# Experts stage: GpSimd waits for the landed token rows at every eighth group of the scatter

## The diff under test

In each round, before the groups 8, 16 and 24, GpSimd waits until the semaphore `scattered` counts all scatters issued so far (16 for each). The scatters, their order and their data are the same.

```diff
+    BURST = 8
...
                 for n in range(NT):
+                    if n and n % BURST == 0:
+                        pool.wait_ge(scattered, 16 * (r * NT + n))
                     pool.indirect_dma_start(xs_d, bass.IndirectOffsetOnAxis(pos[:, r, n:n + 1], 0), h[:, n, :], None).then_inc(scattered, 16)
```

## The program it belongs to

```python
x = x + _L0_attn_ref(_layernorm(x), ...)
x = x + _L0_ffn_ref(_layernorm(x), ...)      # the experts
x = x + _L1_attn_ref(_layernorm(x), ...)
x = x + _L1_ffn_ref(_layernorm(x), ...)

def _L0_ffn_ref(...):
    scores = softmax(xt @ gate_w.T)
    _, idx = top_k(scores + gate_b, 2)
    comb = (weights[..., None] * one_hot(idx, 8)).sum(1)
    for each expert e:
        h = swiglu((xt @ w1 + b1) * (xt @ w3 + b3))
        acc = acc + comb[:, e, None] * (h @ w2 + b2)
    shared = swiglu((xt @ sw1 + sb1) * (xt @ sw3 + sb3)) @ sw2 + sb2
    return acc + shared
```

## The kernel as it stood

| what | before |
|---|---|
| time, median of 3 runs | 3874.39 us |
| profiled execution: its own time | 3876.61 us |
| profiled execution: span in the trace | 3874.8 us |
| mean granted TensorE clock (share of full speed) | 0.861 |
| TensorE busy | 3290.7 us (85%) |
| VectorE busy | 2310.6 us (60%) |
| ScalarE busy | 1364.4 us (35%) |
| GpSimd busy | 160.1 us (4%), 158 instructions |

### Its profile

The page is one execution under the profiler, slowest core; times in us unless marked ns, Lnnn a source line. Parts: engine busy times, 40 slices in busy tenths (PEclk is TensorE's granted clock), DMA queues, the critical chain, the costliest instruction groups (busy, mean ns, idle before and its releaser), DMA issues. The chain is left out here.

```text
span 3874.8 us, 52785 instructions
## 1 busy us (share of the span) xinstructions
PE 3290.7 (85%) x18826; PEld 2533.1 (65%) x18826; DVE 2310.6 (60%) x5801; ACT 1364.4 (35%) x2723; POOL 160.1 (4%) x158
## 2 busy tenths in 40 slices
PE   6999857888899999946898898989898989478877
PEld 3655533454899999913767676868686869345554
DVE  5455315554677777775585858586767673444442
ACT  2233212221344444413535343444444452123222
POOL 0000000006101001000000000000000000000000
PEclk8999968999999999967797979788888886678776
DMA  1000070003789888752101010110111000100000
GB/s 61 22 11 17 11 146 17 11 6 133 258 314 310 312 312 307 272 177 76 42 15 59 13 55 26 42 34 34 34 34 34 34 20 1 53 12 22 12 17 11
DMA packets 203842, 327.21 MB, mean 84 GB/s; under 512 B 37721, under 2 KB 157682, under 8 KB 202418
## 3 DMA queue, kind: packets, MB, share of 16 engines
q1 hardware_dynamic: 197090, 305.90, 24.0%
q0 software_dynamic: 6480, 17.77, 1.2%
HBM read 275.11 MB, written 48.50 MB: 84 GB/s over the span
## 5 line engine op out<-in xcount | busy, mean ns | idle before, releaser
L781 PE MATMUL ex_ps<-ex_xbT,ex_w 128*128 128x128 f32 x4544 | 533.0, 276 | 0.5 <-issue 0.5
L781 PEld LDWEIGHTS ex_ps<-ex_xbT,ex_w 128*128 128x128 f32 x4544 | 526.7, 193 | 4.5 <-issue 0.9
L910 ACT ACTIVATE ex_t<-ex_ps,ex_b 128x128 f32<-128x128 f32 x568 | 208.8, 368 | 349.3 <-PE ex_ps L781 334.4
L1392 PE MATMUL de_ps<-de_hT,de_w 128*128 128x512 f32 x640 | 305.7, 636 | 27.8 <-DMA de_w<-in_w_kqv_dram 13.5
L1392 PEld LDWEIGHTS de_ps<-de_hT,de_w 128*128 128x128 f32 x640 | 128.8, 206 | 188.0 <-issue 186.0
L725 PE MATMUL ex_ps<-ex_xT,ex_w 128*128 128x512 f32 x512 | 232.3, 610 | 14.7 <-DVE ex_gl L1022 11.4
L1022 DVE SCALAR_TENSOR_TENSOR ex_gl<-ex_ps,ex_b,ex_t 128x128 f32<-128x128 f32 (+1 forms) x316 | 123.5, 391 | 139.0 <-ACT ex_t L910 74.1
L725 PEld LDWEIGHTS ex_ps<-ex_xT,ex_w 128*128 128x128 f32 x512 | 98.0, 195 | 134.2 <-issue 114.3
L1749 DVE SCALAR_TENSOR_TENSOR de_ya<-de_kx,de_taps,de_ya 128x512 f32<-128x512 f32 x192 | 142.5, 750 | 49.3 <-ACT de_ya L1588 44.8
L1022 DVE SCALAR_TENSOR_TENSOR ex_gm<-ex_ps,ex_b,ex_t 128x128 f32<-128x128 f32 (+1 forms) x316 | 121.9, 386 | 77.2 <-ACT ex_t L883 47.5
L180 PE MATMUL mx_ps<-mx_hT,mx_w_in 128*128 128x512 f32 x320 | 143.6, 605 | 8.3 <-ACT mx_hT L267 8.3
(11 more groups left out here) (383 smaller groups left out, 6269.3 us busy)
## 6 DMA issues: line engine op xcount, KB each, us to landing
ex_w<-in_w_all_dram SPq DMA_DIRECT2D x144, 1024.0 KB, 6.9
ex_w<-in_w_all_dram SPq DMA_DIRECT2D x72, 512.0 KB, 8.4
de_w<-in_w_kqv_dram SPq DMA_DIRECT2D x80, 256.0 KB, 2.8
de_ab<-alpha_d SPq DMA_DIRECT2D x8, 2048.0 KB, 8.4
ex_xb<-ex_xs_d SPq DMA_DIRECT2D x71, 129.0 KB
ex_xs_d<-ex_blank SPq DMA_DIRECT2D x71, 128.5 KB, 7.3
ex_w<-ex_y_d SPq DMA_DIRECT2D x16, 512.0 KB, 6.2
mx_xin<-in_x_dram SPq DMA_DIRECT2D x8, 512.0 KB, 3.9
```

The lines of the kernel that those rows point to most:

```text
L781: m = pe.matmul(ps[:, n % 4, x * BLK:(x + 1) * BLK], w[:, k, part * HID + c * P:part * HID + (c + 1) * P], xbT[sx][:, k, :], start=(k == 0 ...
L910: act.activation(t1[:, n % 2, 0:BLK], ps[:, n % 4, 0:BLK], ACT.Identity, bias=b13[s][:, 0, n:n + 1]).then_inc(t1_ready, 1)
L1392: m = pe.matmul(ps[:, n % 2, :], w[:, g % SLOTS, k, n % 2 * P:(n % 2 + 1) * P], hT[:, k, :], start=(k == 0), stop=(k == KT - 1))
```

## Forecast, written ahead of the run

GpSimd's chain of scatters was taken to bound the kernel. Five calm waits at 6.5 us with the restart and 3.7 us for the first sum to 10.2 us, giving 3884.5 us (+0.26%), range 3880 to 3889.

## On the chip

Run time stayed within half a per cent, up by 0.32%.

| what | before | after |
|---|---|---|
| time, median of all runs | 3871.61 us (17 runs, 3861.83 to 3877.46) | 3882.91 us (16 runs, 3875.06 to 3890.57) |
| ratio after / before | | 1.0032, 95% interval 1.0023 to 1.0042 |
| profiled execution: span in the trace | 3874.8 us | 3879.1 us |
| mean granted TensorE clock | 0.861 | 0.862 |
| first scatter to last scatter, GpSimd | 891.07 to 975.55: 84.48 us | 888.56 to 983.32: 94.76 us |

What follows compares the result with a forecast made beforehand.

Steps and rivals of the forecast that it cites:

- The chain of scatters bounds the stage: Expert stage: GpSimd's 64 scatters bound the kernel, since block loads and TensorE wait for all; each added microsecond moves the end by one.
- The pace of the scatters: GpSimd in the expert stage: 64 scatters over 84.48 us, one each 1.26 us (0.96 us busy, 0.30 us of issue).
- The price of a calm wait: GpSimd waits while queues are quiet: about 1.25 us extra each, 6.2 us for five, 6.5 us with the restart.
- a restart: Addition to the five calm waits of GpSimd, raising their sum from 6.2 to 6.5 us.
- The first wait, beside the weight loads: GpSimd's wait at about 901.6, meeting weight loads of blocks 0 and 1: 3 to 5 us, 3.7 as the middle.
- The strongest other side: Calm waits under 1.25 us and drained loads at the first: sum about 6 us, 3880.5 us; chance within 0.2%: 0.23.
- A gain would need scatters that issue faster after a drain: GpSimd's scatters: pace 1.26 us is the same under full and light DMA load; chance of a faster kernel 0.03.
- Nothing behind it takes the loss back: Block stage after the scatters: no slack to take it back; it starts from that point with TensorE about 99% busy.

## Review

### Why the prediction was right

The prediction was 3884.5 us, 0.26% slower, from a sum of 10.2 us; measured were 3882.91 us against 3871.61 us, ratio 1.0032 (1.0023 to 1.0042), which is 11.3 us between the medians and 9 to 16 us by the interval. That the time itself comes within 1.6 us of the forecast is in part luck: the kernel before, taken as 3874.39 us from three runs, has a median of 3871.61 us over 17. The main cause is that each of the six waits idles GpSimd until the scatter issued last has landed, in a chain of 64 scatters that ends last in its stage: the chain grew from 84.48 to 94.76 us, and TensorE's first block starts 99.70 us after the first scatter instead of 89.16 us.

- **The chain of scatters bounds the stage, and each microsecond in it moves the end by one.** Right. With the wait put before every group but the first of a round, the chain grew by 105.7 us, TensorE's idle time by 105.2 us and the time by a ratio of 1.027, 105 us (94 to 117 by its interval). With half of the scatters left out, the chain ended before TensorE's shared expert; then the waits lengthened it by 7.7 us and the first block still started at the same 975.62 us.
- **The pace of the scatters, 84.48 us as one each 1.26 us.** Most steps are 1.26 us, but 84.48 us over 63 steps are 1.34 us in the mean: some single issues took up to 1.48 us, and the pause between the rounds is longer. The sum doesn't use this number.
- **The price of a calm wait, 1.25 us.** Right in kind, low in size. It was read from a single row, the wait between the rounds, which idled 1.54 us; the five such waits were then put at 6.5 us, with 0.3 us for a restart that no row shows. The five calm waits idled 1.78 to 1.88 us, 1.53 us more than an issue's 0.30 us, so 7.7 us instead of 6.5 for the five. The wait between the rounds itself took 1.89 us in the trace after and 1.62 to 1.88 us in four others, so the row used was the lowest of six.
- **The first wait, beside the weight loads, 3.7 us.** It idled 3.36 us, 3.06 us more than an issue, at the low end of the 3 to 5 us that were given. The two misses partly cancel, which is luck: 1.2 us too little for the five, 0.6 us too much for the first, and 10.7 us of added idle time in all, against 10.2.
- **The strongest other side, a sum of about 6 us because the landing partly hides in GpSimd's issue overhead.** None of the five calm waits was cheaper than 1.48 us (1.78 - 0.30), so that did not happen.
- **A gain would need scatters that issue faster after a drain.** They don't: after each wait most issues again take 0.96 us, with 0.30 us idle between them.
- **Nothing behind it takes the loss back.** Right for the blocks: 665.57 us before and 666.44 us after. The profiled executions differ by 4.3 us only, because the one after the change was 2.5 us ahead at the first scatter and 4.0 us quicker in the stage's tail, largely by a wait of VectorE for ScalarE (4.46 against 0.99 us) that took 2.50 to 4.46 us in the traces of four other versions of the kernel. Single spans can't show an effect of this size; the repeated timings and the stretch itself do.

That the wait instruction costs by itself was the strongest rival for the measured loss, and it falls: with 56 waits, each for the scatter four before, the time was that of the kernel before (ratio 1.001, 0.9994 to 1.0025). A scatter lands 2.6 us after its issue in the median and GpSimd issues one each 1.26 us, so the one four before has landed, but for two waits beside the weight loads, which idled 1.4 us each. The Trainium skill says, in "DMA: Bandwidth & Descriptors", section "Anatomy of one DMA — SWDGE (gpsimd) path", that a DMA has a fixed cost of about 2.0 us, mostly completion latency; the 2.6 us from issue to landing in this trace are of that size. The table in "Rules for kernel authors" of the same page advises, for a DMA beside compute, to issue it early and wait for it late, so that the fixed cost overlaps. Here it is the issue of further scatters that overlaps, and the two runs, with the wait for the last scatter (105 us) and for the fourth before (nothing clear of noise), agree with it.

### What to carry to other kernels

Price a wait for a DMA by what of its landing is exposed, not by the wait: with a steady issuer, a wait for everything issued costs about one landing less the time from one issue to the next (2.6 less 1.26 us by the medians here; measured were 1.5 us in a calm stretch and 3 us beside large loads), and a wait for a transfer that has landed by then costs nothing that these traces show. Then ask whether that engine's chain ends last in its stage: the same three waits cost nothing once the chain ended before TensorE's own work. Read such a price from several rows, since a single one here was 0.3 us low, and judge an effect of 10 us in 3,900 by the stretch and by repeated timings, not by the difference of two spans.

### What the runs showed of the hardware

TensorE's idle time costs a little beyond itself, and the extra doesn't grow with it. The first 48 matmuls of the blocks took 8.29 us after 15.87 us idle, 7.71 us after 17.31 us, 8.13 us after 26.72 us, 7.14 us after 121.03 us, and 5.60 us where TensorE came to them without idle time. In the 5 us from the first of these matmuls the mean granted clock was 0.50, 0.55, 0.50 and 0.67, in this order, and 1.00 in the first 6 us of the blocks without an idle stretch; 0.50 and 1.00 are its two levels, 1.2 and 2.4 GHz. So the quicker starts are those in which the upper level came back sooner; why it did stays open, each trace being one execution. The 11 us of idle time that the change adds bring no further loss at the restart.

With a wait before every scatter, so that a single one is in flight, GpSimd idled 1.94 us before the next one in the mean (the two waits beside the loads left out), against 1.83 us for the five calm waits after eight scatters in a row; a wait after a row of scatters wasn't dearer than one after a single scatter.
